# Stacking attention keys with one transfer per row, over both halves and both column groups

### What does this kernel compute?

```python
nx = _ln(x, ln1_g, ln1_b)
q = (nx @ wq + bq).reshape(b, s, H, HD).transpose(0, 2, 1, 3)
k = (nx @ wk + bk).reshape(b, s, H, HD).transpose(0, 2, 1, 3)
v = (nx @ wv + bv).reshape(b, s, H, HD).transpose(0, 2, 1, 3)
bias = jnp.where(adj > 0, 0.1 * adj * adj, -jnp.inf)[:, None]
scores = jnp.einsum('bhqd,bhkd->bhqk', q, k) / np.sqrt(HD) + bias
attn = jax.nn.softmax(scores, axis=-1)
out = jnp.einsum('bhqk,bhkd->bhqd', attn, v)
```

### What does the change do?

`qk_parts` is laid out in four places, the queries of the first half, the keys of both halves, and the queries of the second half, so that a slot's keys lie at even steps over halves and groups. One transfer then moves a stacked row block (HI, LO or HI of slot `f`) for both halves and both groups. There are 12 of 256 KB in a batch instead of 24 of 128 KB, with one semaphore for each slot. `kstack` is laid out as slot, half, group, and the score matmul addresses it so. In SyncE's order the store of the first half's queries comes first, and the keys wait for both halves. The waits of ScalarE and VectorE before they write `pt` follow the new layout.

```diff
--- before.py
+++ after.py
@@ -93,6 +93,7 @@
 
     KQ = [(which, blk, m) for blk in range(NBLK) for which in "kq" for m in range(KD)]
     LAST_Q = KQ[-1]
+    PART_AT = {("q", 0): 0, ("k", 0): 1, ("k", 1): 2, ("q", 1): 3}
     FQ = P // HD
 
 
@@ -213,7 +214,7 @@
             ots = a.enter_context(nc.sbuf_tensor("ots", [P, 2, P], F32))
 
         with ExitStack() as a:
-            qk_parts = a.enter_context(nc.sbuf_tensor("qk_parts", [P, NBLK, 2, KD, 2, 512], F32R))
+            qk_parts = a.enter_context(nc.sbuf_tensor("qk_parts", [P, 4, KD, 2, 512], F32R))
 
         with ExitStack() as a:
             raw = a.enter_context(nc.sbuf_tensor("raw", [P, WP + LATE], F32))
@@ -242,7 +243,7 @@
         for name, k, n in (("d", KA, D), ("rzi", KD, 2 * D), ("rzh", KD, 2 * D), ("ni", KD, D), ("nh", KD, D)):
             w_at[name] = late[:, :, o:o + k * n].rearrange("p h (k n) -> p h k n", k=k)
             o += k * n
-        kstack = shared_late[0:3 * HD, 0:HEADS * S].rearrange("p (h s) -> p h s", h=HEADS)
+        kstack = shared_late[0:3 * HD, 0:HEADS * S].rearrange("p (f b m s) -> p f b m s", f=FQ, b=NBLK, m=KD)
         qstack = shared_late[0:3 * HD, HEADS * S:HEADS * S + 2 * HEADS * P].rearrange("p (r h q) -> p r h q", r=2, h=HEADS)
         n2_t = n2_mask[:, :].rearrange("p (h k s) -> p h k s", h=2, k=KD)
         mask = n2_mask[:, :].rearrange("p (r t m) -> p r t m", r=4, t=TT)
@@ -294,7 +295,7 @@
         many_known = sem("many_known")
 
         q_stored = [sem(f"q_stored{i}") for i in range(NBLK)]
-        ks_in = [[sem(f"ks_in{blk}_{f}") for f in range(FQ)] for blk in range(NBLK)]
+        ks_in = [sem(f"ks_in{f}") for f in range(FQ)]
         qs_in = [sem(f"qs_in{i}") for i in range(2)]
         y_out = sem("y_out")
 
@@ -339,38 +340,31 @@
                 p.free_of(sp, ("q", blk, m))
             for m in range(KD):
                 sp.dma_start(q_d[:, m * P:(m + 1) * P, blk * 512:(blk + 1) * 512].rearrange("h p s -> p h s"),
-                             qk_parts[:, blk, 1, m, :, :].bitcast(F32)).then_inc(q_stored[blk], 16)
+                             qk_parts[:, PART_AT["q", blk], m, :, :].bitcast(F32)).then_inc(q_stored[blk], 16)
 
         def sync_heads(sp, p, b):
 
 
-            k_heads = kstack.rearrange("p (m f) s -> p m f s", m=KD)
-
-            def load_keys(blk, f):
+            def load_keys(f):
                 for r, part in enumerate((HI, LO, HI)):
-                    sp.dma_start(k_heads[r * HD:(r + 1) * HD, :, f, blk * 512:(blk + 1) * 512].bitcast(F32),
-                                 qk_parts[f * HD:(f + 1) * HD, blk, 0, :, part, :].bitcast(F32)).then_inc(ks_in[blk][f], 16)
-
-            for m in range(KD):
-                p.free_of(sp, ("k", 0, m))
-            load_keys(0, 0)
-            load_keys(0, 1)
+                    sp.dma_start(kstack[r * HD:(r + 1) * HD, f, :, :, :].bitcast(F32).rearrange("d b m s -> d (b m) s"),
+                                 qk_parts[f * HD:(f + 1) * HD, 1:1 + NBLK, :, part, :].bitcast(F32).rearrange(
+                                     "d b m s -> d (b m) s")).then_inc(ks_in[f], 16)
+
             store_queries(sp, p, 0)
-            load_keys(0, 2)
+            for blk in range(NBLK):
+                for m in range(KD):
+                    p.free_of(sp, ("k", blk, m))
+            load_keys(0)
             sp.wait_ge(q_stored[0], 16 * KD * (b + 1))
             load_queries(sp, 0)
-            for m in range(KD):
-                p.free_of(sp, ("k", 1, m))
-            load_keys(1, 0)
-            load_keys(1, 1)
-            load_keys(0, 3)
-            load_keys(1, 2)
-            load_keys(1, 3)
+            for f in range(1, FQ):
+                load_keys(f)
             store_queries(sp, p, 1)
 
-        def keys_in(eng, b, blk, fs):
+        def keys_in(eng, b, fs):
             for f in fs:
-                eng.wait_ge(ks_in[blk][f], 48 * (b + 1))
+                eng.wait_ge(ks_in[f], 48 * (b + 1))
 
         def linker(eng, signal, steps):
 
@@ -438,10 +432,10 @@
 
             for key in keys:
                 which, blk, m = key
-                side = "kq".index(which)
+                at = PART_AT[which, blk]
                 dve.wait_ge(kq_hi, 8 * b + KQ.index(key) + 1)
-                dve.scalar_tensor_tensor(qk_parts[:, blk, side, m, LO, :], p.room(key)[:, 0:512], col["b" + which][:, m:m + 1],
-                                         qk_parts[:, blk, side, m, HI, :].bitcast(F32), ALU.add,
+                dve.scalar_tensor_tensor(qk_parts[:, at, m, LO, :], p.room(key)[:, 0:512], col["b" + which][:, m:m + 1],
+                                         qk_parts[:, at, m, HI, :].bitcast(F32), ALU.add,
                                          ALU.subtract).then_inc(p.free_sem(key), 1)
 
         def to_tmp(act, p, key, func, n, **how):
@@ -459,7 +453,7 @@
         def act_kq_high(act, p, key):
             which, blk, m = key
             p.full_of(act, key)
-            act.activation(qk_parts[:, blk, "kq".index(which), m, HI, :], p.room(key)[:, 0:512], ACT.Identity,
+            act.activation(qk_parts[:, PART_AT[which, blk], m, HI, :], p.room(key)[:, 0:512], ACT.Identity,
                            bias=col["b" + which][:, m:m + 1]).then_inc(kq_hi, 1)
 
         def act_heads(act, p):
@@ -988,8 +982,7 @@
                     if b + 1 < NBATCH:
                         load_queries(sp, 1)
                 sp.wait_ge(y_out, 16 * TT * NBATCH)
-                for blk in range(NBLK):
-                    keys_in(sp, NBATCH - 1, blk, range(FQ))
+                keys_in(sp, NBATCH - 1, range(FQ))
                 for i in range(2):
                     sp.wait_ge(qs_in[i], 48 * (TT // 2) * NBATCH)
 
@@ -1111,9 +1104,9 @@
                         if 1 <= s <= SLOTS:
                             u, h = divmod(s - 1, 4)
                             if s - 1 == 0:
-                                keys_in(act, b, 0, range(FQ))
-                            if s - 1 == 4:
-                                keys_in(act, b, 1, range(FQ))
+                                act.wait_ge(q_stored[0], 16 * KD * (b + 1))
+                            if s - 1 == 2:
+                                keys_in(act, b, range(FQ))
                             if s - 1 == 6:
                                 act.wait_ge(q_stored[1], 16 * KD * (b + 1))
                             for i in ((0, 1) if (s - 1) % HEADS in BY_SCALAR else (1,)):
@@ -1225,9 +1218,9 @@
                         if s < SLOTS and s % HEADS not in BY_SCALAR:
                             u, h = divmod(s, 4)
                             if s == 1:
-                                keys_in(dve, b, 0, range(FQ))
-                            if s == 5:
-                                keys_in(dve, b, 1, range(FQ))
+                                dve.wait_ge(q_stored[0], 16 * KD * (b + 1))
+                            if s == 2:
+                                keys_in(dve, b, range(FQ))
                             if s == 6:
                                 dve.wait_ge(q_stored[1], 16 * KD * (b + 1))
                             p.full_of(dve, ("t", s, 0))
@@ -1302,13 +1295,12 @@
                         t, h = divmod(s, HEADS)
                         p.unit_clear(pe, ("s", s))
                         if t == 0 and h < FQ:
-                            for blk in range(NBLK):
-                                keys_in(pe, b, blk, [h])
+                            keys_in(pe, b, [h])
                         if h == 0:
                             pe.wait_ge(qs_in[t % 2], 48 * (TT // 2 * b + t // 2 + 1))
                         for i in range(2):
                             ins = pe.matmul(p.room(("s", s))[:, i * 512:(i + 1) * 512], qstack[:, t % 2, h, :],
-                                            kstack[:, h, i * 512:(i + 1) * 512], start=True, stop=True)
+                                            kstack[:, h % FQ, i, h // FQ, :], start=True, stop=True)
                         ins.then_inc(p.full_sem(("s", s)), 1)
 
                     def turn_probs(s):
```

### What did one profiled run look like?

The page is one execution under the profiler, slowest core; times in us unless marked ns, Lnnn a source line. Parts: engine busy times, 40 slices in busy tenths (PEclk is TensorE's granted clock), DMA queues, the critical chain, the costliest instruction groups (busy, mean ns, idle before and its releaser), DMA issues. The chain is left out here.

```text
span 2488.6 us, 56465 instructions
## 1 busy us (share of the span) xinstructions
PE 2262.5 (91%) x21512; PEld 1868.7 (75%) x21512; DVE 1715.5 (69%) x3776; ACT 1384.4 (56%) x2627; POOL 913.5 (37%) x1100
## 2 busy tenths in 40 slices
PE   3799998999899998999989999899998999989997
PEld 3577986779767886778867788677986769867796
DVE  5687567875588655886568865688556876668753
ACT  3686237853388524884258832587336873368632
POOL 1332164422634125341354314543145331534215
PEclk9899999999999999999999999999999999999999
DMA  7322224132231223212241122412124221151210
GB/s 245 107 61 111 60 64 114 47 111 69 79 91 55 102 73 108 69 44 103 73 134 46 45 97 77 130 52 88 53 73 130 61 110 49 48 144 46 109 52 19
DMA packets 181011, 208.34 MB, mean 84 GB/s; under 512 B 13529, under 2 KB 149474, under 8 KB 178402
## 3 DMA queue, kind: packets, MB, share of 16 engines
q1 hardware_dynamic: 180706, 204.29, 26.7%
HBM read 148.66 MB, written 30.41 MB: 72 GB/s over the span
## 5 line engine op out<-in xcount | busy, mean ns | idle before, releaser
L1205 DVE CUSTOM_DVE_ANT_0 psum<-psum,bias 128x1024 f32<-128x1024 f32 x512 | 629.8, 1230 | 213.2 <-PE psum L1310 211.2
L1107 ACT ACTIVATE prob<-psum,negmax 128x1024 f32<-128x1024 f32 x512 | 570.4, 1114 | 69.9 <-DVE negmax L1205 68.5
L1319 PE MATMUL psum<-ident,prob 128*128 128x128 f32 x4096 | 561.0, 280 | 16.3 <-DVE pt L1236 13.0
L1319 PEld LDWEIGHTS psum<-ident,prob 128*128 128x128 f32 x4096 | 444.1, 141 | 122.9 <-issue 120.8
L1123 ACT ACTIVATE pt<-psum 128x512 f32<-128x512 f32 x640 | 368.5, 596 | 207.8 <-PE psum L1319 207.0
L1310 PE MATMUL psum<-late_or_stacks 96*128 96x512 f32 x1024 | 370.8, 444 | 60.5 <-DMA late_or_stacks<-qk_parts 59.6
L1332 PE MATMUL psum<-pt,vtok 128*32 128x128 f32 x8192 | 328.2, 278 | 26.6 <-ACT pt L1123 14.9
L1332 PEld LDWEIGHTS psum<-pt,vtok 128*32 128x32 f32 x8192 | 195.3, 109 | 204.6 <-issue 184.7
L453 ACT ACTIVATE tmp<-psum,cols 128x256 f32<-128x256 f32 (+1 forms) x384 | 196.4, 525 | 246.6 <-PE psum L477 116.2
L1236 DVE COPY pt<-psum 128x512 f32<-128x512 f32 x384 | 263.9, 687 | 10.3 <-PE psum L1319 10.2
L396 POOL TENSOR_SCALAR bias<-adj_i 128x1024 f32<-128x1024 int32 x64 | 235.5, 3680 | 62.2 <-DMA adj_i<-in_adj 31.8
(11 more groups left out here) (133 smaller groups left out, 4674.4 us busy)
## 6 DMA issues: line engine op xcount, KB each, us to landing
late_or_stacks<-late_weights SPq DMA_DIRECT2D x16, 2560.0 KB, 12.8
adj_i<-in_adj SPq DMA_DIRECT2D x64, 512.0 KB, 4.1
adj_i<-in_adj_t SPq DMA_DIRECT2D x64, 512.0 KB, 4.1
late_or_stacks<-qk_parts SPq DMA_DIRECT2D x192, 128.0 KB, 2.4
late_or_stacks<-q_parts SPq DMA_DIRECT2D x192, 128.0 KB, 2.7
q_parts<-qk_parts SPq DMA_DIRECT2D x32, 512.0 KB, 3.8
xin<-in_x SPq DMA_DIRECT2D x8, 1024.0 KB, 5.7
out_y<-x SPq DMA_DIRECT2D x64, 128.0 KB, 1.7
```

The source lines that it names most:

```text
L1107: act.activation(prob[:, s % 2, :], p.room(("s", s)), ACT.Exp, bias=negmax[:, s:s + 1], scale=-1.0, accum_out=rowsum[:, s:s + 1]).then_inc ...
L1205: dve.tensor_tensor_reduce(p.room(("s", s)), p.room(("s", s)), bias[:, t % 2, :], -1.0, BIG, ALU.add, ALU.min, negmax[:, s:s + 1]).then_in ...
L1319: ins = pe.transpose(p.room(("t", s, i))[:, k * P:(k + 1) * P], prob[:, s % 2, (4 * i + k) * P:(4 * i + k + 1) * P], ident[:, :])
```

### How long did it take before?

| | |
|---|---|
| time, median of 3 (lowest, highest) | 2487.06 us (2485.87, 2491.78) |
| the profiled execution: time, span | 2490.37 us, 2488.6 us |
| granted TensorE clock, mean | 0.979 of full speed |
| TensorE busy | 2262.5 us, 91% |
| VectorE, ScalarE, GpSimd busy | 1715.5 (69%), 1384.4 (56%), 913.5 (37%) us |
| transfers into the key stack | 192, of 128 KB each, 2.4 us from issue to landing |
| transfers into the query stack | 192, of 128 KB each, 2.7 us |
| stores of the queries' parts | 32, of 512 KB each, 3.8 us |

### What was predicted before the run?

It took the landing of each batch's last keys, bound by data after the change, to set TensorE's pace at the fourth head. 2.4 us a batch, 19 us over eight batches, gave 2468 us, range 2452 to 2483.

### Faster or slower?

The edit hardly moved the run time (+0.19%).

The kernel with the change takes 2493.13 us (median of 20 runs, 2488.12 to 2496.76), the kernel before 2488.62 us (20 runs, 2484.66 to 2496.47). The ratio is 1.0019, with a 95% interval of 1.0012 to 1.0025: slower by 0.19%, or 4.7 us, which is less than 0.3% but clear of noise. The profiled execution of the changed kernel took 2490.02 us, one of its quicker ones, and that of the kernel before 2490.37 us, slower than its median, so the two spans (2488.1 and 2488.6 us) show none of this loss. Positions within a batch show where it arises.

The account below looks back on a forecast made before the run.

Parts of the forecast that it names:

- the gain at the fourth head: Fourth head's scores, which need the last column group of keys, start 1.2 to 3.0 us a batch sooner; 2.4 taken.
- the clock, expected to rise with the shorter pause: TensorE at the head of each batch: a shorter pause leaves its clock higher, a reason for taking 2.4 us a batch.
- the last group of keys sets the pace: Head of each batch: what counts is when the last keys land, at 684.6 to 686.4 against 687.63.
- the keys would be bound by data and not by issue: Key transfers after the change: 204 to 232 GB/s, so 13.6 to 15.4 us for the keys.
- The sum: Last keys' landing: start at 667.2, plus 17.4 to 19.2 us for keys, queries and latency, giving 684.6 to 686.4.
- 2 us of latency for the last transfer: End of the key transfers: about 2 us of latency, an estimate, counted before the last group lands.
- The first head, put near 675: First scores of the batch, needing one key group and the queries, can go near 675 against 680.22 before.
- The rival named: Key transfers: 256 KB costs twice the issue, 1.4 us, later start paid in full, landing 1.5 us later: 2499 us; slower 0.09.

### Why was the prediction wrong?

The forecast was 2468 us, faster by 0.8%, in a range of 2452 to 2483; measured were 2493.13 against 2488.62, slower by 0.19%. It failed at two steps: the gain at the fourth head, put at 1.2 to 3.0 us a batch, was about 0.3, and the clock, expected to rise with the shorter pause, fell.

The main cause of the loss is TensorE's clock. After the change the pauses ahead of the first heads' scores are short and come one after the other, and TensorE runs the scores and transposes behind them at half speed. Filling the last two pauses with transposes whose results nobody reads, at an unchanged start of the fourth head (13.51 against 13.49 us behind the projections), took the time from 1.0019 to 0.9978 of the kernel before, about 10 us. What wasn't tried is a filling of the right size in the kernel before; one of 62 transposes overran its pauses and cost 0.40%. So it is shown that the low clock behind the fourth head costs more than the whole loss, and by the traces that it is the change that put it there: from the fourth to the eighth head the clock was 1.00 before in five of seven batches, and 0.79 to 0.87 after in all. How much a well-sized filling would have gained before stays open.

Point by point; positions are in us of the profiled executions, in the third of the eight batches, whose projections end at 673.65 in both kernels:

- That the last group of keys sets the pace held. With a third of the key data left out from the second batch on, the time fell to 0.9903 of the kernel before, and from that batch on no head waited for keys.
- That the keys would be bound by data and not by issue held for the merged transfers: the DMA engines' share rose from 0.62 to 0.94 in the stretch from 676 to 680 us, at 229 GB/s. With the same order but transfers of 128 KB it was 0.69 and 155 GB/s at 680 to 684, and the fourth head came 0.9 us later. The Trainium skill, "SBUF — State Buffer", section "Door 1: The DMA port swizzle", says that 32 partitions reach only 8 of 16 ports, about 218 GB/s; the trace's 198 to 229 GB/s in the windows from 668 to 684, the queries' transfers included, agrees with it to within a tenth.
- The first wrong term was the gain at the fourth head, put at 1.2 to 3.0 us a batch. It was 0.3 us (13.81 to 13.49 behind the projections, mean of five batches; 687.63 to 687.34 in the third). The sum gave the keys and queries 17.4 to 19.2 us from 667.2 on; they took 20.1, to 687.34. It let the keys start on the wire with nothing ahead of them, but the 1.05 MB of the query store had been issued at 664.62 to 665.51 only, and such a store takes 3.9 us from issue to landing (median), so part of it was still moving. And it allowed 2 us of latency for the last transfer. The keys' last issue ended at 682.70 and the fourth head went at 687.34, 4.6 us later; the median from issue to landing rose from 2.4 us for 128 KB to 4.8 us for 256 KB. The sum left out a third thing: the new order also issues the second half's query store, another 1.05 MB, from 682.90 on, while the last keys are moving; before, it left at 686.68. No run moves that store alone, so its share isn't known.
- The first head, put near 675, went at 676.77. It came 3.45 us sooner than before, and hardly any of it reached the fourth: at the third head TensorE waited for keys again, 2.67 us.
- The second wrong term had the wrong sign: "a shorter pause also leaves the clock higher", for which the forecast took 2.4 us a batch and not the middle of its range. One pause of 6.57 us, then work at half clock that overlapped with the keys' arrival, and full clock from shortly behind 684 on, became pauses of 3.12, 2.67 and 1.11 us, with a granted clock of 0.62, 0.93, 0.50 and 0.67 in the four windows from 676 to 692. The half clock now falls behind the fourth head, where TensorE waits for nobody: the fifth head follows after 2.55 us instead of 1.73, and from the fourth head to the eighth it takes 8.87 us instead of 8.22 (means of seven batches, whose ranges don't touch). Over all eight batches of the two profiled executions that stretch loses 4.9 us and the fourth heads gain 2.7, so that the eighth heads come 2.1 us later; the medians differ by 4.5 us (2493.13 against 2488.62), and the rest isn't located.
- The rival named, that a 256 KB transfer costs twice the issue (1.4 us) and the later start is paid in full, wasn't what happened. The first three took 0.70 us each (2.10 / 3), near the 0.73 us of the small ones before. The last nine took 1.12 us each (10.10 / 9), with the DMA engines 0.94 to 0.98 busy, so nine issues took nearly as long as fifteen did before (10.98 us), yet the last one ended 3.05 us sooner than before (682.70 against 685.75). The late start cost nothing that can be shown: with the early transfers put back, the time was 1.0014 (1.0003 to 1.0025) of the kernel before, since the last keys' issue then came later. An order that keeps the early start wasn't tried.

The Trainium skill, "TensorE: Matmul & The Clock Gate", section "HAM oscillation — how this bites in real kernels", describes matmuls between waits for DMA that run at the lower clock each time; the trace agrees in kind, with 0.50 granted from 684 to 688 after such waits. Why a single longer pause left the better pattern here isn't settled: only that the place of the slow stretch moved from ahead of the last keys to behind them, and that removing it gives the time back.

### What carries over to other kernels?

A pause that is split into several shorter ones isn't cheaper by the sum of its parts: look at the granted clock of the stretch behind the last of them, where the engine is alone on the path. When transfers are merged, ask what binds them afterwards; here it was the data, so that the last landing hardly moved, and only the last landing counted. Two times 12 transposes a batch that ended inside the waits kept the clock up and paid 10 us; 62 a batch that overran the waits of the kernel before cost 10 us (1.0040), and 68 in the changed kernel gained nothing (1.0024).

### What did the runs show of the hardware?

TensorE stood still for about 3 us at the start of each batch but the first with nothing to wait for. In the changed kernel with a third of the key data left out, and in the changed kernel with transposes that need no data ahead of the scores, the wait is put down to the issue, which means that the profile shows nothing that TensorE waited for (us in total, times, longest), first the former, then the latter:

```profile
PE psum L1302 <- issue: 20.7, 7, 3.5
```

```profile
PE psum L1302 <- issue: 22.1, 7, 3.9
```

These are 3.0 and 3.2 us a time. So of the 3.12 us that the changed kernel's first head seems to wait for queries, most is probably this floor, which no earlier transfer would take away; the single waits scatter from 2.3 to 3.9 us. It comes where the code of one batch ends, inside a conditional branch, and that of the next begins, and in seven batches of eight; whether it is the fetching of code wasn't tried.

The issue of a transfer took SyncE 0.45 us at the median for 512 KB from DRAM and 0.60 us for 128 KB within SBUF (0.59 to 2.21, kernel before). For 256 KB within SBUF it took 0.59 us at the least and 0.82 at the median (kernel after). So at its shortest the issue went by the transfer and not by its bytes; in the third batch of the kernel after, those of 1 to 2 us all fall between 672 and 684, where the DMA engines were 0.94 to 0.98 busy.
